# Two-layer graph network on one core: every second load of an adjacency chunk begun by ScalarE

**Profile.** How to read it: one execution, slowest core, us unless ns; L and a number is a source line. 1 busy time by engine, 2 the same in 40 slices (tenths; PEclk the granted TensorE clock), 3 DMA queues, 4 the chain that set the end, 5 groups by cost and what they waited for, 6 DMA issues and landing times.

```text
span 911.4 us, 17548 instructions
## 1 busy us (share of the span) xinstructions
PE 881.2 (97%) x7996; PEld 277.5 (30%) x7996; DVE 516.6 (57%) x877; ACT 45.2 (5%) x103; POOL 0.2 (0%) x4
## 2 busy tenths in 40 slices
PE   7998799899999999999999999999999999999996
PEld 4332232223333333333333333333333233333331
DVE  2100341545466664775659857588855978763553
ACT  2100101000100010000100010000010000010111
POOL 0000000000000000000000000000000000000000
PEclk9999999999999999999999999999999999999998
DMA  9999999999999998999899997999969999999995
GB/s 382 421 420 422 420 420 421 421 421 420 420 397 421 420 410 340 419 420 421 364 422 395 395 405 284 423 408 396 397 268 400 420 405 390 388 422 420 421 423 213
DMA packets 50619, 362.09 MB, mean 397 GB/s; under 512 B 5616, under 2 KB 5744, under 8 KB 6768
## 3 DMA queue, kind: packets, MB, share of 16 engines
q1 hardware_dynamic: 49392, 358.86, 95.9%
q10 hardware_dynamic: 1152, 2.10, 0.6%
HBM read 358.84 MB, written 2.10 MB: 396 GB/s over the span
## 4 chain that ended last, share of the span: by engine, by line
PE 83%; DMA 16%; DVE 1%; issue 1%; ACT 0%; DVEq 0%
PE banks_ps L439 79%; DMA slots<-adj_chunks 15%; PE banks_ps L430 3%; PE banks_ps L509 1%; PE banks_ps L503 1%; DMA work<-params 0%; DVE work L782 0%; DVE work L774 0%; DVE g L797 0%; ACT agg_sb L610 0%; PE banks_ps L409 0%; PE banks_ps L415 0%; DVE work L672 0%; DVE work L668 0%; DVE sums L792 0%
## 5 line engine op out<-in xcount | busy, mean ns | idle before, releaser
L439 PE MATMUL banks_ps<-slots,yz 128*32 128x512 f32 x5952 | 707.3, 593 | 17.3 <-DMA slots<-adj_chunks 12.6
L439 PEld LDWEIGHTS banks_ps<-slots,yz 128*32 128x32 f32 x5952 | 205.9, 110 | 425.2 <-issue 384.6
L439 PE MATMUL banks_ps<-slots,mixes 128*32 128x512 f32 x1792 | 252.1, 592 | 0.0
L709 DVE TENSOR_TENSOR slots<-slots 128x1024 f32<-128x1024 f32 x56 | 68.5, 1223 | 104.6 <-PE banks_ps L439 104.4
L439 PEld LDWEIGHTS banks_ps<-slots,mixes 128*32 128x32 f32 x1792 | 71.3, 110 | 168.1 <-issue 162.7
L727 DVE TENSOR_TENSOR agg_sb<-agg_sb,banks_ps 32x512 f32<-32x512 f32 x56 | 38.4, 685 | 61.5 <-ACT held L601 60.0
L714 DVE TENSOR_TENSOR slots<-slots 128x1024 f32<-128x1024 f32 x56 | 68.6, 1226 | 1.9
L712 DVE TENSOR_TENSOR slots<-slots 128x1024 f32<-128x1024 f32 x56 | 68.6, 1226 | 1.9
L710 DVE TENSOR_TENSOR slots<-slots 128x1024 f32<-128x1024 f32 x56 | 68.2, 1218 | 0.0
L743 DVE TENSOR_TENSOR g<-banks_ps,g 128x512 f32<-128x512 f32 x8 | 5.5, 691 | 92.6 <-PE banks_ps L509 92.6
L727 DVE TENSOR_TENSOR held<-held,banks_ps 32x512 f32<-32x512 f32 x56 | 38.3, 683 | 1.8
(11 more groups left out here) (64 smaller groups left out, 168.1 us busy)
## 6 DMA issues: line engine op xcount, KB each, us to landing
slots<-adj_chunks SPq DMA_DIRECT2D x340, 1024.0 KB, 11.8
slots<-xT_parts SPq DMA_DIRECT2D x2, 1024.0 KB, 5.8
out<-g ACTq DMA_DIRECT2D x8, 256.0 KB, 7.2
work<-params SPq DMA_DIRECT2D x1, 224.0 KB, 2.6
```

The source lines that it names most:

```text
L439: return pe.matmul(banks_ps[quarter(q), bank, :], stationary, moving, start=first, stop=last)
L709: v.tensor_tensor(a22, a21, a22, ALU.add).then_inc(quads_summed, 1)
```

**Old kernel.**

| what | before |
|---|---|
| time, median of 3 runs | 913.28 us |
| the profiled execution, its own time | 913.16 us |
| its span in the profile | 911.4 us |
| TensorE matmuls busy | 881.2 us (97%) |
| VectorE busy | 516.6 us (57%) |
| ScalarE busy | 45.2 us (5%) |
| transfers, mean over the span | 397 GB/s, 362.09 MB |
| share of the queue that SyncE feeds | 95.9% of 16 engines |
| chain of waits that ended last | PE 83%, DMA 16%, DVE 1%, issue 1% |
| loads of chunks | 340 of 1 MB, 11.8 us from issue to landing (median) |

**Task.**

```python
def layer0(x, adj, weight):
    return (adj @ x) @ weight

def layer1(g_data, g_adj, W):
    a = g_adj + eye(n)
    deg = a.sum(axis=1)
    dinv = where(deg > 0, deg ** (-0.5), 0.0)
    a_norm = dinv[:, None] * a * dinv[None, :]
    return (a_norm @ g_data) @ W

x = layernorm(x + layer0(x, adj, L0_gnn_weight))
x = layernorm(x + layer1(x, adj, L1_gnn_W))
```

**Change tried.** The list of loads is split. SyncE begins those of even index. Those of odd index are begun in ScalarE's program: `load(done)` begins, in order, all of its loads whose `after` is at most `done`, each after its wait on `chunk_used`. It is called once with 0 at the head of ScalarE's program, and then at each step of the plan that TensorE counts. Slots, order within the list, waits and semaphores are the same otherwise.

```diff
@@ block.sync
-            for b, c, s, _, after in loads:
+            for b, c, s, _, after in loads[0::2]:
                 if after > waited:
                     sp.wait_ge(chunk_used, after)
                     waited = after
@@ block.scalar
+            to_load = list(loads[1::2])
+
+            def load(done):
+
+                while to_load and to_load[0][4] <= done:
+                    b, c, s, _, after = to_load.pop(0)
+                    if after:
+                        act.wait_ge(chunk_used, after)
+                    act.dma_start(slots[:, s], adj_chunks[b * CHUNKS + c]).then_inc(slot_loaded[s], 16)
+
+            load(0)
             act.wait_ge(weights_loaded, 16)
...
             for step in plan:
                 if step[0] in ("use", "direct", "sums"):
                     n_stream += 1
+                    load(n_stream)
```

**Predicted.** The prediction took transfers and TensorE to bound the kernel in turn: transfers from 82 to 188 us, TensorE to 797, both nearly full near the end. Sum: 913.3 + 0 bandwidth + 0 issue + 1 landing order = 914.3 us, range 909 to 921.

**Outcome.** New time over old: 1.0102, so slower.

The changed kernel took 922.2 us in the median of 6 runs (920.57 to 925.71), the kernel before 913.15 us beside it (912.65 to 913.8). The ratio is 1.0102, 95% interval 1.009 to 1.0114: slower by 1.0%, some 9 us. The profiled execution took 921.7 us with a span of 919.9 us, 8.5 us more than the 911.4 us of before.

The account below looks back on a forecast made before the run.

Parts of the forecast that it names:

- No bandwidth from a second queue: Whole kernel: one queue already fills all sixteen engines at 420 GB/s, so a second adds none; 0 us.
- Issue is cheap and hides: Load issue: 328 ns each, hidden by nearly five loads under way; some 170 issues, 56 us, on ScalarE; 0 us.
- The longer prologue is absorbed: Start: eight early ScalarE chunks share engines with x, perhaps 3 us, absorbed by fifteen queued chunks before the first starved stretch.
- ScalarE's stop near 262 us is covered by the five loads under way: Turn near 262 us: ScalarE stands some 5 us, its loads not begun; loads under way and SyncE's queue cover it.
- The strong case for slower: Once per block ScalarE's stops leave transfers idle, some 1 us each: 921 us; slower by over 0.2% given 0.37.
- One microsecond for landing order: Last wait near 188 us and final 29 us: paired chunks land together, the first late; 1 us added.
- The case for faster: Starved 106 us and last stretch: interleaved queues move 1% more, 2 us off, 911 us; faster by over 0.2% given 0.22.

**Why the prediction was wrong.**

The prediction was 914.3 us, and the kernel took 922.2. The main cause, worth some 5.5 of the 9 us that the change cost: the change made the kernel 1.0% slower (913.15 us before) because once per block a load of ScalarE falls due in the time in which ScalarE waits for VectorE, begins about 1.8 us late, and the other queue takes the engines for later chunks in the meantime. ScalarE's queue is then behind: from 266 to 272 us it got 32% of the engines and SyncE's 68%. The next but one chunk of ScalarE's queue, due after the fifth step, therefore lands 12.9 to 13.7 us after its issue, against 9.5 to 11.1 us in the kernel before, and TensorE, which comes to it 11.7 to 13.1 us after the issue, stands. That repeats after the turns near 261, 348, 452, 564 and 689 us. The stretch that holds these five waits lost 6.57 of the 8.5 us in the traces, and only 0.96 us with the load on time, so the late load is worth some 5.6 us there. The rest of the loss has another cause; the point on landing order below tells what is known of it.

It takes both parts. With ScalarE beginning that load inside its turn, both queues kept, the kernel took 916.73 us, and the stretch of the five waits lost 0.96 us. With the two halves of the loads exchanged, so that this load fell to SyncE while ScalarE stopped as before, it took 917.12 us, and the stretch lost 1.11 us. With one queue and the load 2.0 us late, it took 912.9 us, no loss at all.

Point by point:

- No bandwidth from a second queue: right. Full stretches moved 418 to 422 GB/s with two queues as with one. But one that was full before no longer was: from 179 to 188 us the change moved 348 GB/s, the kernel before 422.
- Issue is cheap and hides: right. One issue took 334 ns on ScalarE, and the kernel that began ScalarE's late load inside the turn kept all 170 loads on ScalarE and still took 5.5 us less than the change.
- The longer prologue is absorbed: right. Steps on chunks began 3.6 us later; with the first loads given back to SyncE they began 3.3 us earlier, and the kernel took 922.4 us, as long as the change. (ScalarE has seven early chunks, not the eight of the prediction: every second of fifteen.)
- ScalarE's stop near 262 us is covered by the five loads under way, "above all as SyncE's queue keeps the engines full": this is the step that failed. SyncE's queue did keep the engines busy, and that was the harm: the prediction counted bytes and not whose they were. The median of five loads under way is also the wrong number for this place: the plan of the kernel frees no slot for some nine steps ahead of a turn (the turn near 260 us comes after step 110; two loads are due after step 100 and the next only after step 109), so that right after a turn the queue is nearly dry. In the kernel before a load begun at 260.2 us landed in 7.1 us, and the transfers moved only 311, 385 and 332 GB/s in the three stretches of 2 us from 258 us on. The load that is waited for has little room: TensorE comes to it 13.1 us after its issue after the turn near 260 us, and 11.9 us after its issue after the one near 452 us. The kernel before landed these two in 11.1 and 9.5 us, the change in 13.4 each.
- The strong case for slower, that ScalarE's stops leave the transfers idle for about 1 us per block and the kernel takes 921 us, had about the right size and the wrong mechanism. They were hardly idler: from 259 to 272 us, around one stop, the change moved 4.99 MB and the kernel with the load on time 5.05, a difference of some 0.15 us of transfers at 420 GB/s (an estimate).
- One microsecond for landing order at the last wait near 188 us and in the final 29 us: right in kind, short in size. Chunks did land in pairs: in the starved stretch TensorE waited 1.33 us before every second chunk, where it had waited 0.56 us before each. By the prediction's own words, half of the 2.5 us of a chunk at each of two places, the term would have been 2.5 us, and the sum took 1. The traces lost 1.14 us up to the turn near 260 and 0.79 us behind the last first-layer turn. Three other two-queue kernels lost 1.00 to 2.45 us at the start and 0.74 to 1.18 us at the end; a fourth, in which SyncE began all loads around the turns, lost 4.60 us at the start. The kernel with the load on time lost 3.1 us in all in its trace, 3.7 us in its time. That remainder is what two queues cost without a late load; how it divides into causes, and what makes the transfers run short from 179 to 188 us with two queues only, was not tried.
- The case for faster, 1% more moved in the starved stretch of 106 us and in the last 29 us, did not come: the first, from 82 to 188 us, moved 415 GB/s, where it had moved 421. From 872 to 901 us the change did move 422 GB/s instead of 391, but it came there some 8 us behind, with more still to load. Its price was also too high, as 1% of 135 us is 1.35 us and not 2.

The Trainium skill, page "DMA: Bandwidth & Descriptors", section "Queues, rings and completion order", states that each DMA engine takes turns between the queues that have work for it, a packet at a time. The trace agrees that the queues take turns: from 266 to 272 us they had 49.4% and 48.0% with both loads on time, 67.9% and 32.3% with one late. The size of a turn, a packet, no row here shows. A reader who starts from that rule would have asked not whether the engines stay full, but which queue holds the chunk that is needed next.

**What to carry to other kernels.**

When loads are used in a fixed order and one queue already fills the engines, a second queue, as here, adds no bytes and takes away the order. Before splitting a stream over two engines, look at the places where the buffers run low, not at the median in flight, and ask there which load falls into a wait of the second engine. If it has to be split, let the engine that waits for nothing else begin the loads with the least room, or place the issues inside the other's waits. Each took off more than half of the loss here and neither removed it; leaving whole stretches to one of the two queues moved the loss to another place.

**What the runs showed of the hardware.**

- Lateness of 1.8 us in one 1 MB load moved 0.4 MB from one queue to the other in 6 us; the total rate did not show it. With one queue a load 2.0 us late cost nothing.
- With one queue chunks of 1 MB landed singly, 2.5 us apart, in the starved stretch; with two queues they landed in pairs 5.0 us apart (waits of 0.56 us before each chunk, of 1.33 us before every second).
- A small transfer in the queue of large ones waits behind them: the stores of the output, 256 KB on ScalarE's queue, landed in 7.2 us before and in 20.3 us after. The two parts of x, near the head of their own queue, still took 11.9 instead of 5.8 us, as the other queue held seven chunks.
- The time of the changed kernel spread more: 920.57 to 925.71 us in 6 runs, against 912.65 to 913.8 us. With one queue and a late load the spread was again under 1 us, and so it was with the two halves exchanged (916.68 to 917.6 us in 4 runs), so two queues alone do not make it. Why was not tried.
